# Attention and a feed-forward layer in one kernel: PSUM banks alternate from tile to tile, stage borders are reordered, and GpSimd issues the stores of prepared weights and of y1

**Trace summary.** One profiled execution on the slowest core, in us unless ns is written; L12 is line 12 of the kernel. 1 busy time (PEld: TensorE's weight loads), 2 busy tenths in 40 slices (PEclk: granted clock), 3 DMA queues, 4 the chain that ended last, 5 costly groups with the idle time before them and its releaser, 6 DMA issues.

```text
span 1619.0 us, 31582 instructions; the slowest of 8 cores (1593.8 to 1619.0 us)
## 1 busy us (share of the span) xinstructions
PE 1387.3 (86%) x10368; PEld 622.0 (38%) x10368; DVE 1130.4 (70%) x1730; ACT 670.1 (41%) x1234; POOL 571.1 (35%) x748
## 2 busy tenths in 40 slices
PE   2778898898796559988788999898999988999994
PEld 1334444444343224333333444343444333444442
DVE  2257767767857867665766878857788757778846
ACT  1565665665563324333213544312544312544312
POOL 2166667567655435653124200015200014300005
PEclk9999999999897679999899999989999989999997
DMA  8799989999959548998357744447744446744446
GB/s 145 149 212 239 251 235 213 245 233 222 249 130 283 169 134 208 237 247 268 104 192 247 233 158 143 159 167 263 220 158 139 167 163 222 249 170 145 131 160 205
DMA packets 145599, 318.30 MB, mean 197 GB/s; under 512 B 46112, under 2 KB 81952, under 8 KB 145440
## 3 DMA queue, kind: packets, MB, share of 16 engines
q1 hardware_dynamic: 131984, 291.63, 57.0%
q0 software_dynamic: 13456, 24.65, 10.7%
HBM read 257.51 MB, written 74.97 MB: 205 GB/s over the span
## 4 chain that ended last, share of the span: by engine, by line
PE 60%; DVE 13%; DMA 10%; issue 7%; POOL 6%; SPq 2%; ACT 1%; DVEq 0%; POOLq 0%; ACTq 0%
PE ps L791 28%; PE ps L851 13%; PE ps L670 7%; PE ps L663 4%; DMA dn_s<-poutb 3%; DMA yld<-y_s 2%; DMA xin<-x 2%; DVE stF L1028 2%; PE ps L640 1%; DVE hs L1161 1%; PE ps L649 1%; DVE ob L1048 1%; DVE stZ L1028 1%; DVE st L1028 1%; DVE aoT L1099 1%
## 5 line engine op out<-in xcount | busy, mean ns | idle before, releaser
L791 PE MATMUL ps<-xS,ring 128*128 128x512 bf16 x1920 | 467.9, 385 | 35.1 <-DVE cd L1277 18.1
L791 PEld LDWEIGHTS ps<-xS,ring 128*128 128x128 bf16 x1920 | 176.1, 98 | 296.2 <-issue 121.9
L851 PE MATMUL ps<-ring,hs 128*128 128x512 bf16 x960 | 223.6, 393 | 12.1 <-DVE hs L1161 12.1
L791 PE MATMUL ps<-xB,ring 128*128 128x512 bf16 x768 | 202.4, 387 | 0.0
L496 POOL TENSOR_SCALAR mvF<-mvF 128x1 f32<-128x1 f32 x32 | 24.9, 777 | 477.1 <-DVE mvF L1031 475.8
L670 PE MATMUL ps<-w_o,aoT 128*128 128x512 bf16 x512 | 136.7, 415 | 44.9 <-DVE aoT L1099 43.9
L970 ACT COPY gpost<-ps 128x512 f32<-128x512 f32 x96 | 56.3, 587 | 235.9 <-PE ps L791 235.3
L851 PEld LDWEIGHTS ps<-ring,hs 128*128 128x128 bf16 x960 | 95.8, 101 | 130.7 <-issue 29.2
L663 PE MATMUL ps<-xlnT,w_q 128*128 128x512 bf16 x512 | 121.6, 383 | 7.2 <-ACT v_tm L909 7.1
L894 ACT ACTIVATE pex<-ps,nmx 128x64 bf16<-128x64 f32 x512 | 117.2, 327 | 14.7 <-DVE nmx L1090 14.7
L791 PEld LDWEIGHTS ps<-xB,ring 128*128 128x128 bf16 x768 | 76.4, 99 | 94.6 <-issue 7.0
(11 more groups left out here) (104 smaller groups left out, 2129.6 us busy)
## 6 DMA issues: line engine op xcount, KB each, us to landing
ring<-gu_s SPq DMA_DIRECT2D x96, 896.0 KB, 6.5
ring<-dn_s SPq DMA_DIRECT2D x48, 896.0 KB, 5.5
xin<-x SPq DMA_DIRECT2D x64, 256.0 KB, 7.9
xres<-x SPq DMA_DIRECT2D x64, 256.0 KB, 5.5
y_s<-ob SPq DMA_DIRECT2D x32, 512.0 KB, 6.3
y<-cd SPq DMA_DIRECT2D x64, 256.0 KB, 4.9
gu_s<-pout SPq DMA_DIRECT2D x48, 320.0 KB, 7.1
yres<-y_s SPq DMA_DIRECT2D x26, 512.0 KB, 7.0
```

The lines of the kernel that those rows point to most:

```text
L791: mm = pe.matmul(psap[:, bank, :], ring[:, g % NRING, w0:w0 + 128], rhs, start=(k == 0 and M not in ("M7", "M6")), stop=(k == 3), skip_gro ...
L851: mm = pe.matmul(psap[:, bank, :], lhsT, ring[:, g % NRING, r * 512:(r + 1) * 512], start=(c == 0 and M not in ("M7", "M6")), stop=(c == 1 ...
```

**Timings so far.**

- median of 3 runs: 1620.53 us
- the profiled execution's own time: 1620.52 us
- its span, slowest core (all cores): 1619.0 us (1593.8 to 1619.0)
- TensorE matmul busy: 1387.3 us, 86%
- VectorE busy: 1130.4 us, 70%
- ScalarE busy: 670.1 us, 41%
- GpSimd busy: 571.1 us, 35%
- chain that ended last: PE 60%, DVE 13%, DMA 10%, issue 7%, POOL 6%

**Reference program.**

```python
def attn(x, Wq, bq, Wdown, bdown, Wup, bup, Wout, bout):   # x [4, 8192, 1024], 16 heads of 64
    q = x @ Wq + bq
    kv = (x @ Wdown + bdown) @ Wup + bup                   # latent of 256
    q = q.reshape(B, T, H, Dh); kv = kv.reshape(B, T, H, 2 * Dh)
    k, v = jnp.split(kv, 2, axis=-1)
    q, k = apply_rope(q), apply_rope(k)
    att = jnp.einsum('bthd,btgd->bthg', q, k) / jnp.sqrt(jnp.float32(Dh))   # heads of one token
    out = jnp.einsum('bthg,btgd->bthd', jax.nn.softmax(att, axis=-1), v)
    return out.reshape(B, T, D) @ Wout + bout

def ffn(x, w_gate, w_up, w_down):                          # int32 weights, hidden size 3072
    wg, wu, wd = (w.astype(x.dtype) / 127.0 for w in (w_gate, w_up, w_down))
    gate = jnp.einsum('bsd,hd->bsh', x, wg)
    up = jnp.einsum('bsd,hd->bsh', x, wu)
    return jnp.einsum('bsh,dh->bsd', jax.nn.silu(gate) * up, wd)

x = x + layernorm(attn(layernorm(x), ...))                 # y1 in the kernel
x = x + layernorm(ffn(layernorm(x), ...))
```

**Modification.** From tile to tile of the feed-forward pass the two halves of PSUM change places, and the up steps that open a tile wait for each bank by itself. Between up and down stage the first load of the next input, its statistics and its normalization go earlier, the third sum of the hidden layer goes ahead of statistics, and the first down product waits for ten of the hidden blocks before it waits for the eleventh. The stores of prepared weights (both passes) and of y1 are issued by GpSimd and no longer by SyncE.

```diff
--- before.py
+++ after.py
@@ -277,11 +277,10 @@
             else:
                 e.wait_ge(S["v_job"], V_COUNT[J])
 
-        PREP_STEP, PREP_STORE = {}, {}
+        PREP_STEP = {}
         for i in range(NPREP_A):
             at = -2 + (i * 26) // 10
             PREP_STEP.setdefault(at, []).append(i)
-            PREP_STORE.setdefault(at + 2, []).append(i)
 
         def wait_stored(e, i):
 
@@ -357,15 +356,6 @@
                     j = k - 24
                     src = dn_s[:, 7 * j:7 * j + 7, :, :].rearrange("p a b c -> p (a b c)")
                 sp.dma_start(ring[:, g % NRING, :], src).then_inc(S["r%d" % (g % NRING)], 16)
-
-            def down_store(i):
-                q, o = pinb[:, i % 4, 0:4:3, :], poutb[:, i % 2, :, :]
-                sem = S["dout%d" % (i % 2)]
-                c, hf = divmod(i - 48, 2)
-                sp.wait_ge(S["g_prep"], i + 1)
-                sp.dma_start(dn_s[:, 12 + c:84:60, hf, :], q).then_inc(sem, 16)
-                sp.dma_start(dn_s[:, c, hf, :], o[:, 0, :]).then_inc(sem, 16)
-                sp.dma_start(dn_s[:, 24 + c:72:12, hf, :], o[:, 1:5, :]).then_inc(sem, 16)
 
             for n in range(FIRST, LAST):
                 t, s = divmod(n, SLOTS)
@@ -424,11 +414,6 @@
                         sp.dma_start(xres[64 * a:64 * a + 64, B % 2, :],
                                      x_in[B * 128 + a:(B + 1) * 128:2, :]
                                      ).then_inc(S["xr%d" % (B % 2)], 16)
-                if (n - 18) % 4 == 0 and 0 <= (n - 18) // 4 < NBLK:
-                    B = (n - 18) // 4
-                    sp.wait_ge(S["g_add"], B + 1)
-                    sp.dma_start(y1_s[B], ob[:, B % 3, :]
-                                 ).then_inc(S["y1s%d" % (B % 3)], 16)
                 if n == F_AT:
                     sp.wait_ge(S["p_job"], FREE_JOBS)
                     sp.wait_ge(S["p_s"], F_AT // 2)
@@ -441,12 +426,6 @@
                     wait_stored(sp, 2 * g)
                     wait_stored(sp, 2 * g + 1)
                     piece(g)
-                for i in PREP_STORE.get(n, []):
-                    q, o = pin[:, i % 4, 0:4:3, :], pout[:, i % 3, :, :]
-                    sp.wait_ge(S["g_prep"], i + 1)
-                    dst = gu_s[i // 2][:, i % 2, :].rearrange("p (m x) -> p m x", m=7)
-                    sp.dma_start(dst[:, 0:2, :], q).then_inc(S["pout%d" % (i % 3)], 16)
-                    sp.dma_start(dst[:, 2:7, :], o).then_inc(S["pout%d" % (i % 3)], 16)
 
             for k in range(3):
                 sp.wait_ge(S["y1s%d" % k], 16 * ((NBLK - 1 - k) // 3 + 1))
@@ -461,9 +440,6 @@
                         wait_down_stored(sp, 23)
                     if not (t == 0 and k < NRING):
                         piece(PIECES * t + k)
-                    if t == 0 and 5 <= k < 21:
-                        for i in range(3 * (k - 5) // 2, 3 * (k - 4) // 2):
-                            down_store(NPREP_A + i)
                     if t > 0:
                         z = {2: (0, 1), 4: (2, 3), 5: (4, 5), 6: (6, 7)}.get(k, ())
                         for i in z:
@@ -471,7 +447,7 @@
                             if i + 2 < 8:
                                 z_load(8 * (t - 1) + i + 2)
                     if t + 1 < FT:
-                        for i in {26: (0, 1), 28: (2, 3), 30: (4, 5), 33: (6, 7)}.get(k, ()):
+                        for i in {20: (0, 1), 28: (2, 3), 30: (4, 5), 33: (6, 7)}.get(k, ()):
                             f_load(8 * (t + 1) + i)
                     if k == 34:
                         z_load(8 * t)
@@ -543,6 +519,10 @@
                     gp.wait_ge(S["xr%d" % (B % 2)], 32 * (B // 2 + 1))
                     gp.tensor_tensor(ob[:, B % 3, :], ob[:, B % 3, :], xres[:, B % 2, :],
                                      ALU.add).then_inc(S["g_add"], 1)
+                if (n - 17) % 4 == 0 and 0 <= (n - 17) // 4 < NBLK:
+                    B = (n - 17) // 4
+                    gp.wait_ge(S["g_add"], B + 1)
+                    gp.dma_start(y1_s[B], ob[:, B % 3, :]).then_inc(S["y1s%d" % (B % 3)], 16)
                 for i in PREP_STEP.get(n, []):
                     q, o = pin[:, i % 4, :, :], pout[:, i % 3, :, :]
                     gp.wait_ge(S["pin%d" % (i % 4)], 16 * (i // 4 + 1))
@@ -554,6 +534,11 @@
                                      ALU.subtract)
                     gp.tensor_tensor(o[:, 4, :], q[:, 3, :], q[:, 1, :],
                                      ALU.add).then_inc(S["g_prep"], 1)
+                    dst = gu_s[i // 2][:, i % 2, :].rearrange("p (m x) -> p m x", m=7)
+                    gp.dma_start(dst[:, 0:2, :], q[:, 0:4:3, :]
+                                 ).then_inc(S["pout%d" % (i % 3)], 16)
+                    gp.wait_ge(S["g_prep"], i + 1)
+                    gp.dma_start(dst[:, 2:7, :], o).then_inc(S["pout%d" % (i % 3)], 16)
                     if i + 2 < NPREP_A:
                         if i >= 2:
                             wait_stored(gp, i - 2)
@@ -578,6 +563,12 @@
                                  q[:, 3:4, :].broadcast_to([128, 2, 256]), ALU.add)
                 gp.tensor_tensor(o[:, 4, :], q[:, 0, :], q[:, 2, :],
                                  ALU.add).then_inc(S["g_prep"], 1)
+                sem = S["dout%d" % (i % 2)]
+                c, hf = divmod(i - NPREP_A, 2)
+                gp.dma_start(dn_s[:, 12 + c:84:60, hf, :], q[:, 0:4:3, :]).then_inc(sem, 16)
+                gp.wait_ge(S["g_prep"], i + 1)
+                gp.dma_start(dn_s[:, c, hf, :], o[:, 0, :]).then_inc(sem, 16)
+                gp.dma_start(dn_s[:, 24 + c:72:12, hf, :], o[:, 1:5, :]).then_inc(sem, 16)
                 if i + 3 < NPREP:
                     if i >= NPREP_A + 1:
                         wait_down_stored(gp, i - NPREP_A - 1)
@@ -758,22 +749,25 @@
                                       xl2[:, F % 2, c * 128:(c + 1) * 128], ident)
                 tr.then_inc(S["f_x"], 1)
 
             XS = {"M4": 0, "M1": 1, "M3": 2, "M7": 3, "M6": 4}
             for t in range(FT):
                 pe.wait_ge(S["f_sum"], 4 * (t + 1))
                 for u in range(24):
                     U = 24 * t + u
                     g = PIECES * t + u
-                    b0 = 4 * (u % 2)
+                    b0 = 4 * ((u + t) % 2)
                     pe.wait_ge(S["r%d" % (g % NRING)], 16 * (g // NRING + 1))
                     for mi, M in enumerate(FFN_ORDER):
                         bank = b0 + (0, 1, 2, 3, 2, 3, 0)[mi]
                         if mi < 4:
                             if U >= 2:
                                 pe.wait_ge(S["u_d"], 6 * (U - 2) + (6, 2, 3, 4)[mi])
-                            if u < 2 and t > 0:
-                                pe.wait_ge(S["d_d"], 24 * t)
-                                pe.wait_ge(S["d_a"], 12 * t)
+                            if u == 0 and t > 0:
+                                pe.wait_ge(S["d_d"], 24 * (t - 1) + 12 + mi + 1)
+                            elif u == 1 and t > 0:
+                                pe.wait_ge(S["d_d"], 24 * (t - 1) + 16 + 2 * mi + 2)
                             if U == 1 and mi == 1:
                                 for J in range(NJOB - 3, NJOB):
                                     job_count_wait(pe, J)
@@ -795,12 +789,12 @@
                                            skip_group_check=(M in ("M7", "M6")))
                         mm.then_inc(S["u_m"], 1)
                 for si, M in enumerate(DN_ORDER):
-                    s0 = 0 if M in ("M4", "M1", "M7", "M5") else 4
+                    s0 = (0 if M in ("M4", "M1", "M7", "M5") else 4) ^ (4 * (t % 2))
                     for tb in range(4):
                         bank = s0 + tb
                         if M == "M4":
                             if tb == 0:
-                                pe.wait_ge(S["u_h"], 11 * (t + 1))
+                                pe.wait_ge(S["u_h"], 11 * t + 10)
                                 pe.wait_ge(S["u_d"], 6 * (24 * t + 22) + 6)
                         elif M == "M2":
                             if tb == 0:
@@ -835,6 +829,8 @@
                         if M == "M3" and tb == 0:
                             pe.wait_ge(S["u_hl"], 4 * (t + 1))
                         for c in range(12):
+                            if M == "M4" and tb == 0 and c == 10:
+                                pe.wait_ge(S["u_h"], 11 * (t + 1))
                             if M == "M4" and tb == 0 and c == 11:
                                 pe.wait_ge(S["u_hl"], 4 * t + 1)
                             j, r = divmod(12 * si + c, 7)
@@ -856,7 +852,7 @@
                         mm.then_inc(S["d_m"], 1)
                         if t + 1 < FT and tb in (1, 2) and M in ("M4", "M2", "M7", "M6"):
                             e = ("M4", "M2", "M7", "M6").index(M)
-                            bank = (7 if M in ("M4", "M7") else 3) - (tb - 1)
+                            bank = ((7 if M in ("M4", "M7") else 3) - (tb - 1)) ^ (4 * (t % 2))
```

(49 more changed lines are left out.)

**After the run.** Faster: a run takes 2.6% less time than it did.

The changed kernel takes 1577.0 us in the median of 4 runs, the kernel before 1618.8 us on the same chip. The ratio is 0.9737, 95% interval 0.9697 to 0.9777: faster by 42 us. A median is that of all runs; a ratio leaves out runs in which the cores of one die show a lower granted clock and take longer, here one of the four, of 1633.0 us. The profiled execution ran 1576.11 us, with a span of 1574.6 us on its slowest core (1558.6 to 1574.6 on all). Matmuls are busy 1366.8 us (1387.3 before), GpSimd 692.1 us (571.1 before).

A forecast was written before the change was run, and what follows sets the result against it. TensorE was taken to bound the kernel nearly all along, so idle time before its matmuls counts: 1620.5 - 42 (border and ring waits) + 8 (GpSimd in attention), about 1586 us, 8 times in 10 between 1566 and 1610.

The forecast's parts named there:

- The wait for VectorE's last combination: First up matmuls of a feed-forward tile wait 18.1 us in all for the tile before; 17 us taken off.
- The waits for the hidden blocks (hb) and their sums (hs): Between up and down matmuls: 12 of 13.9 us taken off for hb, 6 of 12.1 us for hs.
- the preparation of the down weights, with 72 more issues: First feed-forward tile: GpSimd's preparation lengthens but still ends before the down matmuls want it; no time charged.
- the weight ring: TensorE's waits of 14.5 us, from a SyncE queue standing behind the prepared weights; 7 us taken off.
- GpSimd's stores in attention: 128 more transfers at 625 ns, 80 us upon GpSimd's 333 us busy; 8 us charged as ScalarE sometimes waits.
- GpSimd's queue, in front of its square roots: Attention: if 53 of the issues' 80 us reach TensorE, about 1632 us; chance of a slower kernel 0.12.
- the two GpSimd terms: GpSimd's added issues: 8 us charged in attention, nothing for the 72 in the first feed-forward tile.

**Why the prediction was right, and where it was not.**

**The main cause.** The kernel is faster because TensorE no longer waits at the borders of the feed-forward pass. With the banks and borders changed and every store left with SyncE, the kernel took 1568.3 us against 1622.0 (ratio 0.9663); with the stores alone moved to GpSimd it took 1639.5 us (ratio 1.0096). So the whole gain is that of the borders, and the stores cost time; the whole change measured 0.9737, 1577.0 us against 1618.8. The forecast of 1586 us, 1566 to 1610, named this cause and held the time; several of its terms were off, in both directions.

**The wait for VectorE's last combination, 17 of 18.1 us taken off: right.** The whole 18.1 us went. With the banks fixed again, and all else as changed, the wait was back at 18.1 us in three pieces, and the kernel took 1595.5 us (ratio 0.9835 against 0.9737). The reason is that VectorE still works on the old tile after TensorE has begun the new one; from the timeline of the kernel after, in which the first up matmul started at 872.93 us:

```profile
877.80 0.69 DVE L1274 TENSOR_TENSOR cd<-cd,ps 128x512 f32<-128x512 f32 x1
878.41 0.68 DVE L1276 TENSOR_TENSOR cd<-cd,ps 128x512 f32<-128x512 f32 x1
```

**The waits for the hidden blocks (hb) and their sums (hs), 12 of 13.9 and 6 of 12.1 us taken off: right in kind, too small for hs.** Both went entirely, also where every store was left with SyncE. For hs the prediction took half off because only the third sum moves. In the kernel before, that sum came behind two blocks of statistics and a wait for their load, 7.3 us of VectorE's time in all (814.50 to 821.75 us), while TensorE waited 4.52 us for it; so by this trace the move alone can take the wait off. From the timeline of the kernel before:

```profile
818.74 1.29 DVE L1028 BATCH_NORM_STATS2 stF<-yld 128x6 f32<-128x512 f32 x2 [4.24 <-DMA yld<-y_s]
...
821.75 3.33 DVE L1161 TENSOR_TENSOR hs<-hb 128x6144 bf16<-128x6144 bf16 x1
```

The earlier load works the same way and was not tried apart: VectorE's statistics had waited 29.6 us for their input over the span, and now wait 1.9 us; before and after:

```profile
DVE stF L1028 <- DMA yld<-y_s: 29.6, 7, 6.4
```

```profile
DVE stF L1026 <- DMA yld<-y_s: 1.9, 2, 1.5
```

**A term that was missing: the clock.** The sum counted idle time alone. The groups of feed-forward matmuls add up to 467.9 + 202.4 + 223.6 + 91.6 = 985.5 us busy before and 462.2 + 198.0 + 215.4 + 86.3 = 961.9 us after, for the same 4,032 matmuls: 23.6 us, more than any single wait. Behind the wait of 6.27 us at the first border four matmuls took 1.87 us and the granted clock was 0.65 over 6 us; without the wait they took 1.03 us at 1.00. The Trainium skill, "TensorE: Matmul & The Clock Gate", section "HAM oscillation — how this bites in real kernels", describes this: idle gaps take TensorE to the lower of its two clocks, and the next matmuls pay for it. The trace agrees, with 0.65 against 1.00.

**That the preparation of the down weights, with 72 more issues, still ends before the down matmuls want it: wrong.** This is the step that failed outright; the sum put it at nothing. GpSimd's last sum for it ended at 745.9 us before (745.27 + 0.67), and its last store was issued at 781.8 us after. From the timeline of the kernel before, and then of the kernel after:

```profile
745.27 0.67 POOL L579 TENSOR_TENSOR poutb<-pinb 128x256 bf16<-128x256 bf16 x1
```

```profile
781.08 0.75 POOL L571 DMA_DIRECT2D dn_s<-poutb  x1
781.90 0.22 POOL L472 TENSOR_SCALAR mvF<-mvF 128x1 f32<-128x1 f32 x1
...
783.50 1.24 ACT L875 ACTIVATE xl<-yld,mvF 128x1024 bf16<-128x1024 f32 x1 [27.70 <-POOL mvF L478]
783.91 2.85 SPq L358 DMA_DIRECT2D ring<-dn_s  x4
...
785.84 1.44 PE L785 MATMUL ps<-xS,ring 128*128 128x512 bf16 x3 [24.56 <-ACT gpost L968]
```

The square root for the next tile stands behind the 24 steps in GpSimd's queue, ScalarE waits 27.70 us for it with the up stage's copies behind, and TensorE waits 24.56 us. With the stores of the down weights alone given back to SyncE this wait was gone, so the moved issues make it; but the kernel took 1583.0 us, since the waits for the weight ring were back (16.1 us on core 5) and the matmuls of the stage took 7 us more. ScalarE's new order isn't what costs the time: with the normalization put back behind the up stage the kernel took 1579.1 us, and TensorE waited 20.5 us at one stroke for the first down weights, whose load at 783.91 us also waits for GpSimd's stores. The 7 us taken off for the weight ring were too few (all 14.5 us that TensorE waited for it went), but this stall took their place; the first up stage came out 4 us shorter, 177.1 against 181.4 in the median of the cores.

**GpSimd's stores in attention, 8 us charged: about half of what they cost.** Attention grew from 596.2 to 611.6 us, by 15.4. With the 96 stores of gate and up weights given back to SyncE it took 595.8 us, and the kernel 1560.0 us against 1624.0, the ratio 0.9625 against 0.9737; the 32 stores of y1 add no time that the medians of the cores show. The work itself was sized well: GpSimd was busy 405 us of the first 600 where it had been 333, 72 us more where 80 were forecast. The prediction looked for the price in GpSimd's queue, in front of its square roots. The trace shows another one on VectorE: the softmax product, 64 times, took 1076 ns against 863 in the median of the cores, 13.6 us together. The Trainium skill, "GPSIMD Engine Reference", section "8. Key points", says that GpSimd shares its SBUF interfaces with VectorE and contends with VectorE instructions that have two SBUF inputs. The trace agrees: this product reads two tensors in SBUF, while the maximum (from PSUM) stayed at 685 ns and the sum (one input) at 673. It is GpSimd's sums that the product collides with, though, and not its issues: beside issues alone it took 680 ns, beside a sum 1691 ns in the mean, and more products met a sum than before (196 of 512 against 163). How the 15.4 us divide between this and GpSimd's queue stays open; TensorE's matmuls in attention were busy 5.6 us longer and its idle time was 9.3 us longer in the medians of the cores.

**The sum on core 5.** Waits gone 58.6, wait for ScalarE longer by 29.8 - 2.5 = 27.3 (its row before stands below), a new one of 0.7 for the ring, matmuls shorter by 23.6: -54.2 us. Attention there +12.3 (first up matmul at 599.5 and 611.8 us). Together -41.9, against spans that differ by 1619.0 - 1574.6 = 44.4; 2.5 us are not laid to any of these.

```profile
PE ps L791 <- ACT gpost L972: 2.5, 1, 2.5
```

That the forecast came within 9 us is in part luck, as its errors cancel: the borders and the clock gave more than was taken off, the two GpSimd terms cost more than was charged.

**What to carry to other kernels.**

A wait of TensorE can cost its length and the slower matmuls behind it, so a sum over removed waits should also compare the busy time of the same matmuls; many short waits can cost more than one long one. Before stores are moved to an engine that seems to have room, count its whole queue up to the next thing that others wait for, and look at what its other work is moved onto: here 96 stores moved to GpSimd made a stage some 15 us longer, in part perhaps because GpSimd's sums met VectorE's products more often, while 32 others cost no time that shows. Changes that come together are best timed apart: here the borders with the 96 stores left at SyncE (ratio 0.9625) were better than the whole (0.9737).

**What the runs showed of the hardware that was not expected.**

An issue of a weight store takes GpSimd 565 or 776 ns in attention, depending on the transfer (the whole change with the banks fixed, which leaves GpSimd's program as it is; columns: busy us, mean ns):

```profile
L538 POOL DMA_DIRECT2D gu_s<-pin x48 | 37.2, 776 | 0.0
L541 POOL DMA_DIRECT2D gu_s<-pout x48 | 27.1, 565 | 1.8 <-issue 1.8
```

The 128 KB transfer is the dearer of the two, the 320 KB transfer the cheaper, so bytes don't set the price of an issue. A VectorE product with two SBUF inputs that started 0.06 us after a GpSimd sum took 3.38 us in the place of 0.67 and ended 0.55 us after the third of three sums in a row, while the sums took 1.17, 1.16 and 0.67 us (the whole change, core 5, at 448.53 us). And the first up stage keeps the same 673 or 674 matmuls busy for 158.8 us with seven waits of 24.4 us in all, 152.0 us with the waits of the whole change, and 148.1 us where ScalarE normalizes the next input behind that stage, so that the long wait comes behind the stage's last matmul (all on core 5); there the down matmuls pay, and the down stage takes 83.2 us against 80.9 in the medians. The window of the last:

```profile
613.90:785.00 171.10, 148.09 (x674) 62.32 (x673) 135.76 (x170) 68.55 (x88) 140.91 (x180) 0.95 0.82 224
```
